# The attention's products with the values, one tile in each step

**Trace summary.** The page is one execution under the profiler, slowest core; times in us unless marked ns, Lnnn a source line. Parts: engine busy times, 40 slices in busy tenths (PEclk is TensorE's granted clock), DMA queues, the critical chain, the costliest instruction groups (busy, mean ns, idle before and its releaser), DMA issues.

```text
span 2457.3 us, 38223 instructions
## 1 busy us (share of the span) xinstructions
PE 1996.7 (81%) x14330; PEld 1114.8 (45%) x14330; DVE 1338.4 (54%) x2616; ACT 1183.2 (48%) x2287; POOL 724.2 (29%) x1045
## 2 busy tenths in 40 slices
PE   5578786787786778786878856639999999999998
PEld 3213322622232612232622213627776777777776
DVE  4476663886574796575687725813333433334332
ACT  2289893297783287783378953302121212212121
POOL 1064401355441346441254621431111111111111
PEclk8679997878997878897878877869999999999999
DMA  3344310165430155330053220072224224221211
GB/s 116 108 117 135 122 49 14 34 166 154 138 111 13 34 147 167 129 124 22 1 143 126 88 71 1 27 258 32 35 35 104 32 34 110 32 35 31 32 32 22
DMA packets 194531, 195.52 MB, mean 80 GB/s; under 512 B 123030, under 2 KB 158426, under 8 KB 194410
## 3 DMA queue, kind: packets, MB, share of 16 engines
q1 hardware_dynamic: 168298, 111.19, 16.7%
q0 software_dynamic: 24512, 78.04, 11.7%
q10 hardware_dynamic: 1600, 4.72, 0.6%
HBM read 83.51 MB, written 88.36 MB: 70 GB/s over the span
## 4 chain that ended last, share of the span: by engine, by line
PE 56%; DVE 17%; ACT 10%; DMA 7%; issue 7%; SPq 1%; POOL 1%; DVEq 0%; ACTq 0%; POOLq 0%
PE ps L1298 16%; PE ps L1313 15%; PE ps L1118 6%; ACT ps L863 6%; PE ps L1142 4%; PE ps L1129 4%; ACT E L871 4%; PE ps L1050 3%; DVE mn L1553 3%; DVE E L1686 3%; PE ps L1043 3%; DVE st L1357 2%; DMA tT<-xg_d 2%; DMA ks<-qk_d 1%; PE ps L1225 1%
## 5 line engine op out<-in xcount | busy, mean ns | idle before, releaser
L1553 DVE TENSOR_REDUCE mn<-ps 128x1 f32<-128x1024 f32 x384 | 467.5, 1220 | 168.2 <-PE ps L1129 165.0
L989 ACT ACTIVATE h<-ps,b1T 128x256 f32<-128x256 f32 x408 | 171.3, 471 | 661.9 <-PE ps L1298 661.9
L863 ACT ACTIVATE ps<-ps,mn 128x1024 f32<-128x1024 f32 x384 | 422.1, 1099 | 88.3 <-DVE mn L1553 88.0
L871 ACT ACTIVATE E<-ps 128x1024 f32<-128x1024 f32 x384 | 396.9, 1034 | 125.9 <-PE ps L1142 120.9
L1298 PE MATMUL ps<-tT,w1s 128*128 128x256 f16 x3672 | 410.2, 274 | 46.9 <-DMA tT<-xg_d 46.9
L1298 PEld LDWEIGHTS ps<-tT,w1s 128*128 128x128 f16 x3672 | 360.8, 98 | 94.6 <-DMA tT<-xg_d 47.8
L1313 PE MATMUL ps<-w2s,h 128*128 128x384 f16 x2448 | 403.4, 326 | 0.0
L1129 PE MATMUL ps<-ks,qs 96*128 96x512 f16 x768 | 269.0, 438 | 130.0 <-ACT ps L863 93.3
L1142 PE MATMUL ps<-qs,ks 119*128 119x512 f16 x768 | 267.5, 434 | 95.8 <-ACT E L871 63.6
L1313 PEld LDWEIGHTS ps<-w2s,h 128*128 128x128 f16 x2448 | 239.5, 98 | 154.6
L814 POOL DMA_INDIRECT out_dram<-yo,meta x68 | 106.1, 1560 | 688.1 <-DVE yo L1751 625.9
(11 more groups left out here) (228 smaller groups left out, 2106.9 us busy)
## 6 DMA issues: line engine op xcount, KB each, us to landing
qk_d<-stg SPq DMA_DIRECT2D x72, 256.0 KB
at<-in_L_ffn_w_dram POOLq DMA_DIRECT2D x24, 768.0 KB, 5.7
w_d<-at POOLq DMA_DIRECT2D x48, 384.0 KB, 3.5
qs<-qk_d SPq DMA_DIRECT2D x48, 192.0 KB, 2.9
ks<-qk_d SPq DMA_DIRECT2D x48, 192.0 KB, 4.1
w1s<-w_d POOLq DMA_DIRECT2D x6, 1152.0 KB, 7.0
w2s<-w_d POOLq DMA_DIRECT2D x6, 1152.0 KB, 12.5
xb<-in_x_dram SPq DMA_DIRECT2D x4, 1536.0 KB, 8.7
```

Of the source, the lines that this page charges most:

```text
L863: nc.scalar.activation(scratch, scratch, ACT.Exp, bias=mn[r % 2][:, k:k + 1], scale=-1.0, accum_out=rsum[r % 2][:, k:k + 1]).then_inc(exps ...
L871: nc.scalar.activation(E[:, t, :], p2_slot.rearrange("p a n -> p (a n)"), ACT.Exp, scale=-1.0, accum_out=csum[:, t:t + 1]).then_inc(probs, 1)
L989: last = nc.scalar.activation(h32[:, o, :], bank(q % 3)[:, (o % 2) * TT:(o % 2 + 1) * TT], ACT.Gelu, bias=b1T[:, e * FO + o:e * FO + o + 1 ...
L1553: nc.vector.tensor_reduce(mn[r % 2][:, k:k + 1], p1_slots[g % 2].rearrange("p a n -> p (a n)"), axis=AX.X, op=ALU.min).then_inc(maxima, 1)
```

**Starting point.**

| what | value |
|---|---|
| time, median of 3 runs | 2460.01 us (2457.1 to 2468.81) |
| the profiled execution, its own time | 2459.14 us |
| the profiled execution, its span | 2457.3 us |
| busy, TensorE (PE) / VectorE (DVE) / ScalarE (ACT) | 1996.7 / 1338.4 / 1183.2 us |
| mean granted TensorE clock | 0.884 of full speed |
| `mx` L1553 on VectorE | 384 times, mean 1220 ns |
| `e1` L863 on ScalarE | 384 times, mean 1099 ns |
| `e2` L871 on ScalarE | 384 times, mean 1034 ns |
| `p1` L1129, one matmul (two in a step) | 768 times, mean 438 ns |
| `p2` L1142, one matmul (two in a step) | 768 times, mean 434 ns |
| products with the values L1118, one record | 3072 records, mean 433 ns |

**Computes.**

```python
attn = softmax(einsum('bhnd,bhmd->bhnm', q, k) * scale, axis=-1)
attn = attn * Gh                                   # a 0/1 mask of token groups
attn = attn / (attn.sum(axis=2, keepdims=True) + 1e-08)
out = einsum('bhnm,bhmd->bhnd', attn, v)           # the products with the values
```

**Change tried.**

`pvs` makes the products of one tile instead of two. Tile 0 stays at step 7 of its group; tiles 1 to 6 come at steps 0 to 5 of the next group and tile 7 also at step 5 (before: pairs at steps 7, 0, 2 and 3). The eviction moves from step 5 to step 6 and the store from step 6 to step 7. For a batch's last head, which has no next group, the tiles follow one another as before.

```diff
 # DMA queue
-                        if k == 6 and in_group(r, 3):
+                        if k == 7 and in_group(r, 3):
                             store_head(r - 3)
 # TensorE
-            def pvs(h, u):
+            def pvs(h, t):
-                pe.wait_ge(values_scaled, h * 2 + u // 2 + 1)
-                if u == 0 and h > 0:
+                pe.wait_ge(values_scaled, h * 2 + t // 4 + 1)
+                if t == 0 and h > 0:
                     pe.wait_ge(head_out, h)
-                for t in (2 * u, 2 * u + 1):
-                    quarters(vp[:, t, :], E[:, t, :], t == 0, t == NT - 1).then_inc(values_used, 1)
+                quarters(vp[:, t, :], E[:, t, :], t == 0, t == NT - 1).then_inc(values_used, 1)
...
-                        if k in (0, 2, 3) and in_group(r, 3):
-                            pvs(r - 3, (0, 2, 3).index(k) + 1)
-                for u in range(1, 4):
-                    pvs(b * NH + NH - 1, u)
+                        if k < 6 and in_group(r, 3):
+                            pvs(r - 3, k + 1)
+                        if k == 5 and in_group(r, 3):
+                            pvs(r - 3, NT - 1)
+                for t in range(1, NT):
+                    pvs(b * NH + NH - 1, t)
 # VectorE
-                        if k == 5 and in_group(r, 3):
+                        if k == 6 and in_group(r, 3):
                             evict(r - 3)
```

**After the run.** Run time stayed within half a per cent, down by 0.39%.

Over ten runs of each, the kernel after the change took 2454.26 us (2446.85 to 2459.65) and the kernel before it 2462.0 us (2456.8 to 2473.7): ratio 0.9961, 95% interval 0.9945 to 0.9978, so it is faster by about 0.4%, or 9.6 us by the ratio (the medians themselves lie 7.7 us apart).

A forecast was written before the change was run, and what follows sets the result against it. The prediction took ScalarE's two exponentials, about 2.1 us, to bound each attention step. A gain of 25 us less 14 us given back left 11 us, hence 2449 us, with a range of 2432 to 2472.

The forecast's parts named there:

- A pair ahead of a side item holds ScalarE up: First three batches' attention: two tiles' products before TensorE's work for the next batch delay ScalarE; worth about 0.5 us.
- Half of 17 us gained in each of three batches, 25 us: First batch's ScalarE waits due to TensorE's order, some 17 us; half assumed to go in each of three batches.
- 14 us given back: Cost of the tiles' new places, the whole pair at step 5 and added changes of TensorE's tile shape: 14 us.
- The last batch, having no side items, should not move: Last batch's attention: TensorE has no work for a next batch there, so no change in time.
- The DMA waits on the log rows are not touched: Attention's waits for log rows from the DMA: claimed to stay as before.
- The way to the other side: Step 6's eviction delays VectorE's reduction; step 7's first exponential 0.7 us late in most of 46 groups; adds 32 us, near 2481.

**Why the prediction was right in its direction and size, and where its steps failed.**

2449 us (2432 to 2472) was forecast, 11 us below the 2460 us known then, and 2454.26 us was measured, 9.6 us below the kernel before by the ratio 0.9961. The cause of the outcome: in the first three batches ScalarE waits less where a pair of tiles had stood and more where tiles now stand, and little is left; in the last batch the change is worth more, but a wait on the DMA queue takes it away. With the change in the first three batches alone the kernel was 0.23% faster (interval 0.07 to 0.39%), with it in the last batch alone 0.05%, an interval that includes none. The attention of the first three batches took 749.0 us with single tiles against 754.7 us with pairs (means of three profiles each). That difference rests on the medians more than on these traces: a fourth profile with pairs there had 746.1 us, and one with the new pair moved from step 5 to step 4 had 754.9 us.

- **A pair ahead of a side item holds ScalarE up, and halving it takes about 0.5 us off: right.** A wait of 1.09 us became one of 0.51 us.
- **Half of 17 us gained in each of three batches, 25 us, and 14 us given back: the direction right, the terms not.** The first batch alone was read and taken three times. By batch the attention went from 241.1 to 235.7 us, from 257.2 to 257.0 us and from 256.5 to 256.3 us: what was gained in these profiles is in the first batch. In the other two, the groups of heads 14 and 26, where products of a side item stand at steps 5 and 6, grew by 3.2 us each. Over the three batches ScalarE's waits that fell sum to 31.8 us, some 12 us of them waits on the DMA and not on the pairs, and those that rose to 23.5 us. Against 25 us forecast some 20 us fell behind the pairs, and against 14 us, which no row had priced, 23.5 us rose; a part of what rose only shortened a later wait on the DMA, so the two sums are not to be subtracted. Counted in groups of these batches, 19 of 36 got shorter by 0.3 us or more, 18.1 us together, and 8 longer by as much, 13.2 us together. The pair at step 5 stands ahead of side items as the old pairs did: the second exponential's waits at step 6 rose from 5.7 to 11.8 us. With the pair moved to step 4 these waits moved to step 5, and the kernel was no faster (2444.13 against 2444.37 us, both with a load in the DMA queue moved). The change of TensorE's tile shape was not tested by itself; in the kernel after, from its start to that of the next product, a lone tile takes 0.57 us and a pair 1.00 us, so two lone tiles cost TensorE 0.14 us more than a pair.
- **The last batch, having no side items, should not move: wrong, and the step that failed.** Its nine groups of heads 37 to 45 went from 166.2 to 158.9 us (166.2 to 167.3 us in three profiles with pairs there, 158.4 to 159.1 us in four with single tiles). With pairs, the three steps before step 7 held scores alone, the granted clock fell to 1.2 GHz (0.86 over the stretch against 0.97 after), and the pair took up to 1.94 us instead of 1.07 us at the group's border. In the kernel before the clock stayed at 1.00 in the group of head 43, and there the pairs cost nothing: 16.8 us, against 17.0 and 16.8 us with single tiles. When TensorE was given repeated score products in these steps, with the pairs left in place, the clock stood at 1.00 and the nine groups took 161.5 us instead of 167.3 us, for more work. The kernel as a whole, at 2455.77 us against 2459.57 us, does not tell this from noise; the groups do. The page of the Trainium skill "TensorE: Matmul & The Clock Gate" says in its Part 1 that "the default state is throttled, and activity releases the throttle"; the trace agrees: with the added products the granted clock of the nine groups went from 0.84 to 1.00.
- **The DMA waits on the log rows are not touched: wrong too.** Head 47's wait for its log rows grew from 6.68 to 14.88 us, and gave the last batch's gain back. The queue works through its list in order and had the load of the batch's heads ahead of these rows, which waits for GpSimd's last weight chunk; that chunk does not come as much earlier as the heads now do. With that load behind the log rows, the change took the last batch from 216.8 to 207.3 us and the kernel from 2459.57 to 2444.37 us. So it is luck that the total came this near the forecast: two misses in the last batch cancel.
- **The way to the other side, the eviction's wait for the pair of step 5: there, but smaller.** It was sized at 0.7 us in most of 46 groups, 32 us. ScalarE's waits at step 7 rose by 5.6 us in three batches (1.5 to 7.1 us), in 5 of 31 groups; in the others VectorE's reduction was early enough. With the pair moved to step 4, and one tile left at step 5, these waits fell by about a quarter, so only a part of them hangs on that pair.

**What to carry to other kernels.**

Here splitting a burst gained only where the new places had slack: add up the pacing engine's waits step by step, in the steps that give work and in those that take it, and in each batch, not in one taken three times. Look at the granted clock in the light steps too, since an engine with short gaps everywhere can still be given the lower clock, and the next burst pays for it (here 1.94 us instead of 1.07 us). And before counting a stage's gain, look for the queue entry that waits on an engine with its own pace, and ask what stands behind it.

**What the runs showed of the hardware that was not expected.**

TensorE's clock fell although no gap between its products was longer than 0.58 us in the stretch from 1346 to 1352 us shown above; more work in the same steps kept it at 1.00 and made the groups shorter.

ScalarE's recorded durations grew in a stretch in which it was never idle. In the kernel after, its timeline has these first exponentials there:

```profile
1395.93 1.17 ACT L863 ACTIVATE ps<-ps,mn 128x1024 f32<-128x1024 f32 x1
...
1402.19 1.22 ACT L863 ACTIVATE ps<-ps,mn 128x1024 f32<-128x1024 f32 x1
...
1408.45 1.26 ACT L863 ACTIVATE ps<-ps,mn 128x1024 f32<-128x1024 f32 x1
```

The starts are three steps apart each time, 6.26 us, or 2.09 us for a step, while the duration grows from 1.17 to 1.26 us. Nothing is slower; the records overlap more. So the page's higher mean after the change (1107 against 1099 ns) is no cost, and steps are read from starts.
